# Cross attention: every exponential over two heads, one signal and one wait of TensorE per pair

**Profiler page.** The page is one execution under the profiler, slowest core; times in us unless marked ns, Lnnn a source line. Parts: engine busy times, 40 slices in busy tenths (PEclk is TensorE's granted clock), DMA queues, the critical chain, the costliest instruction groups (busy, mean ns, idle before and its releaser), DMA issues.

```text
span 2734.0 us, 39026 instructions
## 1 busy us (share of the span) xinstructions
PE 2702.6 (99%) x14209; PEld 1776.6 (65%) x14209; DVE 2355.2 (86%) x1808; ACT 1875.7 (69%) x2754; POOL 103.3 (4%) x51
## 2 busy tenths in 40 slices
PE   8999999999999999999999999999999999999998
PEld 5888888888544444444444444467756788888887
DVE  7778778776799999999999999967759888888896
ACT  5454454443799999999999999825621677777775
POOL 1000000000000000000000000000000400000000
PEclk9999999999999999999999999999999999999999
DMA  6676676677655555565556565331352999999995
GB/s 223 217 267 232 233 268 228 236 267 242 179 134 137 130 139 137 132 141 131 141 125 143 127 143 125 94 107 63 109 193 89 359 358 345 348 347 348 348 343 195
DMA packets 246371, 555.14 MB, mean 203 GB/s; under 512 B 20162, under 2 KB 86082, under 8 KB 216892
## 3 DMA queue, kind: packets, MB, share of 16 engines
q1 hardware_dynamic: 242636, 544.74, 62.5%
q0 software_dynamic: 3584, 8.39, 1.4%
HBM read 424.93 MB, written 128.12 MB: 202 GB/s over the span
## 4 chain that ended last, share of the span: by engine, by line
PE 96%; DVE 2%; DMA 1%; ACT 1%; issue 0%; POOL 0%; SPq 0%; DVEq 0%; POOLq 0%
PE PS L454 20%; PE PS L465 17%; PE PS L2114 13%; PE PS L735 12%; PE PS L2059 10%; PE PS L782 6%; PE PS L1024 6%; PE PS L1114 2%; PE PS L472 2%; PE PS L724 1%; PE PS L279 1%; PE PS L1082 1%; PE PS L761 1%; PE PS L2153 1%; DMA RAW<-in_gw 1%; PE PS L1047 1%
## 5 line engine op out<-in xcount | busy, mean ns | idle before, releaser
L575 DVE TENSOR_TENSOR AC<-AC,PR 128x2048 f32<-128x2048 f32 x448 | 988.5, 2285 | 1.6 <-ACT PR L536 1.0
L536 ACT ACTIVATE PR<-PS 128x512 f32<-128x512 f32 x1024 | 567.4, 610 | 54.2 <-PE PS L454 41.8
L454 PEld LDWEIGHTS PS<-QS,KS 128*128 128x128 f32 x2048 | 364.0, 187 | 332.8 <-ACT PR L540 182.4
L454 PE MATMUL PS<-QS,KS 128*128 128x512 f32 x2048 | 562.3, 415 | 0.6 <-ACT PR L540 0.5
L540 ACT ACTIVATE PR<-PS 128x1024 f32<-128x1024 f32 x512 | 502.4, 1051 | 0.0
L465 PE MATMUL PS<-PR,VC 128*32 128x512 f32 x4096 | 492.5, 598 | 0.7 <-ACT PR L536 0.7
L633 DVE TENSOR_TENSOR WL<-RAW,WH 128x2048 fp32r<-128x2048 f32 x192 | 436.4, 2287 | 60.9 <-ACT WH L628 60.9
L628 ACT ACTIVATE WH<-RAW 128x2048 fp32r<-128x2048 f32 x192 | 362.2, 1913 | 12.5 <-PE PS L1114 5.2
L465 PEld LDWEIGHTS PS<-PR,VC 128*32 128x32 f32 x4096 | 106.8, 109 | 216.3 <-issue 169.9
L2114 PE MATMUL PS<-WVH,CL 128*128 128x512 f32 x512 | 199.3, 389 | 1.6 <-DVE bv_s L1922 1.6
L735 PE MATMUL PS<-WL,XEH 128*128 128x512 f32 x512 | 200.5, 392 | 0.0
(11 more groups left out here) (306 smaller groups left out, 3941.6 us busy)
## 6 DMA issues: line engine op xcount, KB each, us to landing
KS<-kh_d SPq DMA_DIRECT2D x256, 256.0 KB
RAW<-in_gw SPq DMA_DIRECT2D x64, 1024.0 KB, 5.7
RAW<-in_up_w SPq DMA_DIRECT2D x64, 1024.0 KB, 5.5
RAW<-in_down_w SPq DMA_DIRECT2D x64, 1024.0 KB, 5.4
kh_d<-KH SPq DMA_DIRECT2D x32, 1024.0 KB, 4.8
kl_d<-KL SPq DMA_DIRECT2D x32, 1024.0 KB, 9.5
v_d<-VS SPq DMA_DIRECT2D x128, 256.0 KB, 5.8
KS<-kl_d SPq DMA_DIRECT2D x128, 256.0 KB
```

The costliest lines, as they stand in the source:

```text
L454: pe.matmul(PS[:, m % RING, :], KS[N % 2][:, j, t * P:(t + 1) * P], QS[bg % 2][:, j, :], start=True, stop=True).then_inc(s_s, 1)
L536: nc.scalar.activation(PR[tile % BUFS][:, 2 * hp + jj], PS[:, bank + jj, :], ACT.Exp, scale=SCALE).then_inc(s_exp, 1)
L575: v.tensor_tensor(a[i % 2][:], a[i % 2][:], p[:], ALU.add).then_inc(s_acc, 1)
```

**Timings so far.**

| | before |
|---|---|
| time, median of 3 runs | 2733.38 us (2732.22 to 2734.7) |
| profiled execution: its own time, span of the trace | 2735.77 us, 2734.0 us |
| granted TensorE clock, mean | 0.997 |
| exponentials of 512 columns (line 536) | x1024, 610 ns each |
| exponentials of 1024 columns (line 540) | x512, 1051 ns each |
| sums of tiles on VectorE (line 575) | x448, 2285 ns each |
| busy in the stretch 1200 to 1300 us | PE 100.00, DVE 99.80, ACT 94.18 us |

**Reference program.**

```python
# _L0_xattn_ref: query (2, 512, 512), key = value = context (2, 8192, 512), float32
q, k, v = query @ Wq.T + bq, key @ Wk.T + bk, value @ Wv.T + bv     # 16 heads of 32
att = jnp.einsum('bhqd,bhkd->bhqk', q, k) / jnp.sqrt(jnp.float32(D_K))
att = jnp.where(mask == 0, -jnp.inf, att)
scores = jax.nn.softmax(att, axis=-1)
out = jnp.einsum('bhqk,bhkd->bhqd', scores, v)
...
return out @ Wo.T + bo
```

**Patch.**

`halved` is now false for every pair, so all 1024 pairs of scores are exponentiated by one instruction over 1024 columns. The scores' semaphore rises at the odd score of each pair only, and TensorE waits at the even score only; `told` converts a number of scores into the number of signals.

```diff
         def halved(u):
-            return u % 4 in (0, 3)
+            return False
 
         def exponentials(m):
             return m + 1 if halved(m // 2) else m // 2 * 2 + 2
+
+        TOLD = [m for m in range(2 * BATCH // 2) if halved(m // 2) or m % 2]
+
+        def told(scores):
+            return scores // BATCH * len(TOLD) + sum(m < scores % BATCH for m in TOLD)
...
                 if m >= RING:
-                    pe.wait_ge(s_exp, exponentials(m - RING))
+                    if halved((m - RING) // 2) or m % 2 == 0:
+                        pe.wait_ge(s_exp, exponentials(m - RING))
...
-                pe.matmul(PS[:, m % RING, :], KS[N % 2][:, j, t * P:(t + 1) * P], QS[bg % 2][:, j, :],
-                          start=True, stop=True).then_inc(s_s, 1)
+                mm = pe.matmul(PS[:, m % RING, :], KS[N % 2][:, j, t * P:(t + 1) * P], QS[bg % 2][:, j, :],
+                               start=True, stop=True)
+                if m % BATCH in TOLD:
+                    mm.then_inc(s_s, 1)
...
                 if halved(u):
                     for jj in range(2):
-                        act.wait_ge(s_s, 2 * u + jj + 1)
+                        act.wait_ge(s_s, told(2 * u + jj + 1))
...
                 else:
-                    act.wait_ge(s_s, 2 * u + 2)
+                    act.wait_ge(s_s, told(2 * u + 2))
```

More of the change, by code:

```diff
@@ L423, in attention_sync @@
                     if bg >= 2:
-                        sp.wait_ge(s_s, (bg - 1) * J * GT)
+                        sp.wait_ge(s_s, told((bg - 1) * J * GT))
                     load_queries(sp, bg % 2, bg)
                 if N >= 2:
-                    sp.wait_ge(s_s, (N - 1) * J * KT)
+                    sp.wait_ge(s_s, told((N - 1) * J * KT))
                 if N >= 2:
```

**Forecast.** The prediction took a TensorE-ScalarE loop to bound the cross attention: its period grows 0.87 us to 4.83 us, 256 periods by 223 us, so 2733 + 223 = 2956 us. It predicted 2955 us, range 2920 to 2985 us.

**After the run.** Run time went up by 8.4%.

| | before | after |
|---|---|---|
| time, median | 2732.8 us (2730.93 to 2734.7, 4 runs) | 2961.89 us (2960.38 to 2962.52, 4 runs) |
| ratio to before, 95% interval | | 1.0839 [1.0825, 1.0852] |
| span of the profiled execution | 2734.0 us | 2960.7 us |
| granted TensorE clock, mean | 0.997 | 0.997 |
| ScalarE busy; idle ahead of the attention's exponentials | 1875.7 us; 54.2 us | 1843.4 us; 312.2 us |

The account below looks back on a forecast made before the run.

Parts of the forecast that it names:

- That the loop, not the work of an engine, is the limit: Cross attention: a loop through TensorE and ScalarE in turn sets the period, 3.96 us before and 4.83 us forecast.
- That the saved signals and waits are worth nothing: Scores' signals and TensorE's waits in the cross attention: saving them was claimed to bring nothing visible in the rows.
- That the two exponentials grow from 1.09 to 1.96 us, 0.87 us a period, 223 us in all: Between scores 15 and 22: two 1024-column instructions replace two of 512; 256 periods grow by 223 us.
- That the stretch from score 22 through the value products stays: TensorE's part of the loop, from score 22 through the value products: claimed unchanged, no size given.
- That ScalarE would be idle for over a microsecond a period: ScalarE in cross attention: its work falls to 3.6 us for four pairs, then it idles waiting for score 15.
- The other side, that VectorE keeps the pace near 2730 us: Cross attention: loop slack and shorter ScalarE work leave VectorE setting 2730 us; chances 0.04 same, 0.04 faster.

**Why the kernel became slower, and what was forecast rightly.**

The kernel became slower because the cross attention runs at the pace of one loop between TensorE and ScalarE, and the two exponentials in that loop went from 512 to 1024 columns. Number the 8 score matmuls that TensorE makes in one batch 15 to 22. They fill a ring of 6 PSUM banks, so score 22 needs the bank of 16. ScalarE's pairs are (14, 15), (16, 17) and so on; before, it took the heads of these two pairs one by one. The loop is: the first score behind the value products (15), its exponential, the next exponential (16), the bank that this one frees, the last score of the batch (22), the 16 value products behind it in TensorE's fixed order, and again a first score.

With pairs taken whole, 14 can no longer be taken ahead of 15, and 16 frees its bank only together with 17. From the start of score 15 to the end of the second exponential it took 0.53 + 1.09 = 1.62 us before and takes 0.60 + 1.96 = 2.56 us after; the rest, 2.3 us, is unchanged. The period was 3.96 us and is 4.88 us. Over all 256 periods the growth is 0.89 us on the average: the measured 229 us (2732.8 to 2961.89 us).

The forecast named this loop and the two pairs that the change pulls into it, and gave 2955 us, 7 us under the measured median. Step by step:

- *That the loop, not the work of an engine, is the limit.* Held. With (16, 17) alone taken head by head the kernel took 2854.66 us, with (14, 15) alone 2859.35 us, each some 105 us less than with both wide, although ScalarE executes more instructions in both. With all exponentials wide and the batch cut one score later, on the boundary of a pair, it took 2857.1 us with the same instructions, so the number of wide instructions is not the cause either.
- *That the saved signals and waits are worth nothing.* Held for the pairs that were wide before. Restoring the narrow exponentials and keeping the coarser signals at those pairs gave 2732.59 us, 1.0003 [0.9993, 1.0012] of the time before.
- *That the two exponentials grow from 1.09 to 1.96 us, 0.87 us a period, 223 us in all.* Right in kind, slightly short. After the change the first starts at 1304.91 and the second ends 1.03 us after its start at 1305.84, at 1306.87, which is the forecast 1.96 us. But the first starts 0.60 us behind the start of score 15 (1304.31), where 0.53 us was carried over from the narrow form. The difference goes with the width of this exponential: with (14, 15) alone taken head by head it was 0.54 us (1307.85 to 1308.39), with (14, 15) wide and (16, 17) head by head 0.60 us (1303.69 to 1304.29). Why is open. The ordinary period came out at 4.88 us where 4.83 us was forecast, a growth of 0.92 us. The average over all 256 periods grew less, by 229 / 256 = 0.89 us where 0.87 us was forecast, in part because the seven periods in which ScalarE also copies a head group's output out grew by 0.36 us only (4.54 to 4.90 us). The forecast counted all periods alike, and these few made its total come out a little closer than its period.
- *That the stretch from score 22 through the value products stays.* Held: 2.29 us before (1304.59 to 1306.88), 2.27 us after (1306.91 to 1309.18).
- *That ScalarE would be idle for over a microsecond a period.* Held: 1.10 us ahead of (14, 15) in the period shown, 312.2 us over the kernel.
- *The other side, that VectorE keeps the pace near 2730 us.* It did not: VectorE, nearly without gaps before (1.6 us idle ahead of its sums), was idle 171.3 us ahead of them after, for the exponentials.

The profile before gave little sign of all this. The chain put 96% on TensorE and 1% on ScalarE, and TensorE, VectorE and ScalarE were busy for 100.00, 99.80 and 94.18 of 100 us. The sign was one weight load that had waited 0.22 us for an exponential, once in every period. TensorE's busy time did not show the wait, since a matmul's modelled end covered it. The larger entry on the page before, 182.4 us of the score loads' idle time put down to the wide exponentials, is mostly no such wait. It stands ahead of score 15, 0.84 us at a time, where the value products run in any case: from their first weight load to the load of score 15 it took 1.86 us before (1305.02 to 1306.88) and 1.85 us after (1307.33 to 1309.18), where the same 0.84 us is put down to no engine. ScalarE had little room either: before, the exponential of 15 started 0.69 us behind that of 14 (1302.76 to 1303.45), where the next one followed after 0.50 us, so it stood still for only about 0.2 us of a period. The Trainium skill, "Perfetto Trace Analysis", section "Optimization Strategy", says that the same gap repeated over a stretch can mean that the buffers for the next tile do not suffice; the trace agrees as far as that gap is a wait for one of 6 banks. No run here had more banks.

What wide instructions save is also in the traces. Before, exponentials of 512 columns follow each other at 0.50 us (starts at 1303.45 and 1303.95). After, four of 1024 columns take 3.78 us with the last one 1.03 us long, so they follow each other at (3.78 - 1.03) / 3 = 0.92 us. By these starts a pair taken whole saves about 0.08 us; by ScalarE's busy time, 32 us less over the 512 pairs that became wide, it is 0.06 us. The Trainium skill, "ScalarE: Activation LUTs", section "Rules for kernel authors", gives about 0.83 ns for each element; the step from 0.50 to 0.92 us for 512 more columns is 0.82 ns for each, so the trace agrees. None of this shows in the time, since ScalarE's work was not the limit.

**What to carry to other kernels.**

Widening an instruction saves its own engine a little, but it starts only when its last input is there and frees its first buffer only when its last output is written. Where a ring of buffers ties two engines together, find the loop and count which instructions stand in it, then keep those narrow and widen the others: here the two pairs outside the loop were wide before the change (no run took them head by head, so their price is not measured). If an instruction in the loop must be wide, cut the batches on its boundary; moving the cut by one score was worth 105 us.

**What the runs showed of the hardware.**

Two sizes. Behind the first score of a batch, with ScalarE idle, a wide exponential started 0.60 us behind the start of its last score matmul (1304.31 to 1304.91, all wide), a narrow one 0.54 us behind it (1307.85 to 1308.39, with the pair (14, 15) alone split). Where the last score was the second of the batch, a wide one started 0.52 us behind it (1308.68 to 1309.20, with the batch cut between pairs), so the place in the batch counts as well as the width. And the wait of a score for a freed bank costs little beyond the wait: 0.04 us pass from the end of the exponential to the start of the weight load and the matmul (1306.87 to 1306.91).
